# Two token stages and the query stage written out by units, in a kernel of two layers

## The edit

- `mamba` keeps the first normalisation's rstd in RSTD. The token stage of layer 0 works out its scale from it for all 32 tiles, and takes no statistics of X.
- `ffn_tokens` is written out over eight units; the normalised tokens are written straight to XF, layer 1 turns X itself, the turned tokens are evacuated once, into XNT, and the logits gather in two PSUM banks and are copied out in two halves.
- `qkv` is written out over eight units; TensorE turns X itself; the query scale is multiplied into the weights; ScalarE makes the first and second bf16 part, VectorE the rests and the third part. Its weights are loaded at the start of the experts stage of layer 0, into constants that are no longer used. QA and KA become one tensor, ROWS; its constant rows come in two loads. Of the 48 first row copies SyncE sends 32 and GpSimd 16.
- In attention the first maxima are sent before the row copies of the second slot.
- Barriers and semaphore clearing stand behind pairs of stages (tokens and route, query stage and attention). The Blocks of experts, query stage and attention leave out GpSimd's drain.

```diff
 # mamba, ln_power
-                nc.gpsimd.tensor_tensor(MV[:, p, :, 1:2], MV[:, p, :, 1:2],
-                                        k.POWER[:, 0:TT].unsqueeze(2), ALU.pow).then_inc(s_lrs[p], 1)
+                nc.gpsimd.tensor_tensor(k.RSTD[:, bass.ds(16 * p + 2 * j, TT)], MV[:, p, :, 1], k.POWER[:, 0:TT],
+                                        ALU.pow).then_inc(s_lrs[p], 1)
 # ffn_tokens
+                pool.wait_ge(s_var, 1)
+                for g in range(NT // 8):
+                    v = VAR[:, 8 * g:8 * g + 8]
+                    nc.gpsimd.tensor_tensor(v, v, k.POWER[:, 0:8], ALU.pow).then_inc(s_rstd, 1)
...
+                link(nc.vector.tensor_tensor(VAR[:], k.RSTD[:], k.RSTD[:], ALU.mult))
+                nc.vector.tensor_scalar(VAR[:], VAR[:], -EPS, 1.0 + EPS, ALU.mult, ALU.add).then_inc(s_var, 1)
+                for u in range(UNITS):
+                    dve.wait_ge(s_rstd, u // 2 + 1)
+                    if u >= SLOTS:
+                        dve.wait_ge(s_xf, u - SLOTS + 1)
                     for t in range(4):
                         last = nc.vector.scalar_tensor_tensor(
+                            XW[:, u % SLOTS, t], X[:, 4 * u + t, :], VAR[:, 4 * u + t:4 * u + t + 1], k.cf("lnw"),
+                            ALU.mult, ALU.mult)
+                    last.then_inc(s_xw, 1)
+                    dve.wait_ge(s_xw, u + 1)
+                    nc.vector.tensor_tensor(unit(tokens, u), XW[:, u % SLOTS],
+                                            k.cf("lnb").unsqueeze(1).broadcast_to((P, 4, D)), ALU.add).then_inc(s_xf, 1)
+            for half in range(2):
+                dve.wait_ge(s_lg, half + 1)
+                at = NT // 2 * half
+                nc.vector.tensor_copy(k.LOG[:, :, at:at + NT // 2],
+                                      logit(at, NT // 2).rearrange("p (n e) -> p e n", e=NE))
...
+            for u in range(UNITS):
+                act.wait_ge(s_tr, u + 1)
+                nc.scalar.activation(k.XNT[:, 512 * u:512 * u + 512], tbank(u), ACT.Copy).then_inc(s_kept, 1)
...
+            def logits(u):
+                pe.wait_ge(s_kept, u + 1)
+                for t in range(4):
+                    n = 4 * u + t
+                    last = nc.tensor.matmul(logit(n), k.XNT[:, P * n:P * n + P], router, start=True, stop=True)
...
+            for u in range(UNITS):
+                if norm:
+                    pe.wait_ge(s_xf, u + 1)
+                if u >= BANKS:
+                    pe.wait_ge(s_kept, u - BANKS + 1)
+                for t in range(4):
+                    last = nc.tensor.transpose(tbank(u, P * t, P * t + P), unit(tokens, u)[:, t, :], k.c("ident"))
+                last.then_inc(s_tr, 1)
+                if u:
+                    logits(u - 1)
 # experts
-    with nc.Block() as block:
+    with nc.Block(no_gpsimd_drain=True) as block:
         @block.sync
         def _(sp):
+            if layer == 0:
+                load_projections(sp, dram, k)
 # qkv
+            for hh in range(2):
+                sp.dma_start(k.RW[HROWS * hh + BROW:HROWS * hh + HROWS], dram["rows"][hh]).then_inc(s_b, 16)
+            sp.wait_ge(s_b, 32)
+            sp.wait_ge(s_p2[0], 1)
+            copy_rows(sp, k, 0, 0, range(len(PAIRS)), k.s_rows[0])
+            copy_rows(sp, k, 1, 0, range(2), k.s_rows[1])
...
             load_experts(sp, dram, k, 1)
+            sp.wait_ge(s_more, 48)
...
             nc.gpsimd.memset(k.VX[:], 1.0).then_inc(s_one, 1)
+            pool.wait_ge(s_b, 32)
+            pool.wait_ge(s_p2[0], 1)
+            copy_rows(pool, k, 1, 0, range(2, len(PAIRS)), k.s_rows_too)
...
+            for u in range(UNITS):      # VectorE
+                rest(u)
+                values(u)
+                if u == 0:
+                    third(0)
+                elif u > 1:
+                    third(u - 1)
+            third(UNITS - 1)
...
+            for u in range(UNITS):      # ScalarE
+                if u + 1 < UNITS:
+                    turned(u + 1)
+                first(u)
+                if u == 0:
+                    second(0)
+                elif u > 1:
+                    second(u - 1)
+            second(UNITS - 1)
...
+            for u in range(UNITS):      # TensorE
+                if u + 1 < UNITS:
+                    turned(u + 1)
+                projected(u)
 # attention
-    with nc.Block() as block:
+    with nc.Block(no_gpsimd_drain=True) as block:
...
-            for p in slots:
-                copy_rows(sp, k, p, 1, on_sync, s_q[p])
+            copy_rows(sp, k, 0, 1, on_sync, s_q[0])
             maxima(0, 0)
+            copy_rows(sp, k, 1, 1, on_sync, s_q[1])
 # staged
-        nc.all_engine_barrier()
-        nc.clear_and_free_semaphores(sems)
-        nc.all_engine_barrier()
+def released(nc, sems):
+
+    nc.clear_and_free_semaphores(sems)
+    nc.all_engine_barrier()
```

More of the change, by code:

```diff
@@ L888, in ffn_tokens, with unit, tbank, logit @@
     router = k.cf("router0" if norm else "router1")
[L889 to L907, removed]
+    BANKS = 4
+    VAR = sb("VAR", [P, NT])
+    XW = sb("XW", [P, SLOTS, 4, D])
+    s_var, s_rstd, s_link = sem("variance"), sem("rstd"), sem("links")
+    s_xw, s_xf, s_tr, s_kept, s_lg = (sem(n) for n in (
+        "tokens_weighted", "tokens", "turned", "turned_kept", "logits"))
+    tokens = k.XF if norm else X
+    def unit(t, u):
+        return t[:, 4 * u:4 * u + 4, :]
+    def tbank(u, a=0, z=512):
+        return ps[:, u % BANKS * 512 + a:u % BANKS * 512 + z]
+    def logit(n, z=1):
+        at = 512 * (BANKS + n // (NT // 2)) + NE * (n % (NT // 2))
+        return ps[:, at:at + NE * z]
     with nc.Block() as block:
@@ L918, in _ @@
         @block.vector
         def _(dve):
-            done = 0
             if norm:
[L923 to L950, removed]
+                link = Links(dve, s_link)
@@ L954, in normed @@
[L954 to L965, removed]
@@ L986, in _ @@
         @block.tensor
         def _(pe):
[L988 to L1005, removed]
+            def logits(u):
[3 more added lines that the diff above has]
+                    last = nc.tensor.matmul(logit(n), k.XNT[:, P * n:P * n + P], router, start=True, stop=True)
+                if u % (UNITS // 2) == UNITS // 2 - 1:
+                    last.then_inc(s_lg, 1)
@@ L1008, in route @@
+            for u in range(UNITS):
[8 more added lines that the diff above has]
+                    logits(u - 1)
+            logits(UNITS - 1)
 def route(nc, sb, ps, sem, k, layer, choices):
@@ L1382, in qkv @@
[L1382 to L1385, removed]
+    WQ, SCALES, BQ = k.c("earlier"), k.c("later"), k.c("slot")
+    BV = WQ[:, 3 * D:4 * D]
+    slots = range(SLOTS)
+    s_one, s_bq = sem("ones_set"), sem("weights_scaled")
+    s_b, s_more = sem("row_consts_loaded"), sem("attn_consts_loaded")
     def two(name):
         return [sem(f"{name}{p}") for p in slots]
-    s_x, s_tr, s_xt, s_qk, s_v, s_qf, s_vx, s_parts = (two(n) for n in (
-        "a_tokens", "a_turned", "a_turned_kept", "qk_psum", "v_psum", "qk_kept", "v_kept", "qk_parts"))
+    s_tr, s_xt, s_qk, s_v, s_p0, s_rest, s_vx, s_p1, s_p2 = (two(n) for n in (
+        "a_turned", "a_turned_kept", "qk_psum", "v_psum", "qk_first_part", "qk_rest", "v_kept", "qk_second_part",
+        "qk_third_part"))
@@ L1413, in _ @@
             load_experts(sp, dram, k, 1)
-            sp.wait_ge(s_b[1], 16 * (2 * SLOTS + 3))
+            sp.wait_ge(s_more, 48)
         @block.gpsimd
@@ L1418, in _, with rest @@
             nc.gpsimd.memset(k.VX[:], 1.0).then_inc(s_one, 1)
-            with pool.Fori(0, turns) as j:
-                for p in slots:
-                    pool.wait_ge(s_tr[p], j + 1)
-                    nc.gpsimd.tensor_copy(XS4[:, p], k.X[:, bass.ds((turns * p + j) * 4, 4), :]).then_inc(s_x[p], 1)
+            pool.wait_ge(s_b, 32)
+            pool.wait_ge(s_p2[0], 1)
+            copy_rows(pool, k, 1, 0, range(2, len(PAIRS)), k.s_rows_too)
         @block.vector
         def _(dve):
-            dve.wait_ge(s_w, 48)
+            def rest(u):
+                p, n = u % 2, u // 2
+                if n:
+                    dve.wait_ge(s_p2[p], n)
+                for i in range(2):
+                    dve.wait_ge(s_p0[p], 2 * n + i + 1)
+                    last = nc.vector.scalar_tensor_tensor(QF[:, p, i], bank(p, 1 + i), BQ[:, i:i + 1],
+                                                          k.QK[:, i, 0, cols(u)], ALU.add, ALU.subtract)
+                last.then_inc(s_rest[p], 1)
@@ new lines, in third, with values @@
+            def third(u):
+                p, n = u % 2, u // 2
+                dve.wait_ge(s_p1[p], n + 1)
+                dve.wait_ge(s_rest[p], n + 1)
+                nc.vector.tensor_tensor(k.QK[:, :, 2, cols(u)], QF[:, p], k.QK[:, :, 1, cols(u)],
+                                        ALU.subtract).then_inc(s_p2[p], 1)
+            def values(u):
+                p, n = u % 2, u // 2
+                dve.wait_ge(s_v[p], n + 1)
```

(131 more changed lines are left out.)

80 lines of the change are left out of this document (39 added, 41 removed).

## The program it belongs to

```python
x = _layernorm(x + _L0_attn_ref(x, ...))   # mamba2 with a memory
x = _layernorm(x + _L0_ffn_ref(x, ...))    # one expert of 8 per token, and a shared one
x = _layernorm(x + _L1_attn_ref(x, ...))   # 16 heads, distance bias
x = _layernorm(x + _L1_ffn_ref(x, ...))    # two experts of 8 per token, and a shared one

# _L0_ffn_ref begins
normed = (x - mu) * rsqrt(var + EPS) * ln_w + ln_b
xf = normed.reshape(-1, 128)
logits = xf @ router_w                      # 128 x 8
# _L1_ffn_ref begins
scores_aE = x_aD @ router_DE                # no normalisation of its own
# _L1_attn_ref begins
qkv = x @ W_qkv + b_qkv                     # 128 x 384
```

## The kernel as it stood

| what | us |
|---|---|
| median of 3 runs (lowest, highest) | 1189.59 (1188.99, 1192.87) |
| the profiled execution, its own time | 1188.47 |
| its span | 1186.7 |
| mean granted clock of TensorE | 0.873 |
| first normalisation's last X ends / first work of the token stage, layer 0 | 358.5 / 360.52 |
| last logits copied / first work of route | 404.7 / 406.03 |
| experts of layer 0, last X ends / first work of the query stage | 572.1 / 576.77 |
| query stage, last of VectorE ends / last issue of SyncE ends | 623.0 / 628.4 |
| first matmul of attention | 630.12 |
| attention, last X ends / first work of the token stage, layer 1 | 905.6 / 912.97 |
| its last logits copied / first work of route | 934.65 / 935.94 |
| one VectorE tensor_tensor of 128x512 from SBUF (L1216) | 0.68 |

### Its profile

The page is one execution under the profiler, slowest core; times in us unless marked ns, Lnnn a source line. Parts: engine busy times, 40 slices in busy tenths (PEclk is TensorE's granted clock), DMA queues, the critical chain, the costliest instruction groups (busy, mean ns, idle before and its releaser), DMA issues. The chain is left out here.

```text
span 1186.7 us, 24827 instructions
## 1 busy us (share of the span) xinstructions
PE 900.6 (76%) x8184; PEld 653.1 (55%) x8185; DVE 750.6 (63%) x2052; ACT 501.1 (42%) x1092; POOL 478.1 (40%) x657
## 2 busy tenths in 40 slices
PE   1589999999982578991364888888885668999950
PEld 1577888888752445661243555555553535666730
DVE  6368989988847544554294777777751455555545
ACT  0345554544421221442450666666663222343414
POOL 3111222211122064454305466667421057777652
PEclk9789999999955589996685999999997579999985
DMA  7060000000000012323527144444200012333514
GB/s 272 0 269 1 1 0 0 0 0 0 0 0 1 0 40 57 78 58 88 140 68 183 31 57 57 57 56 53 36 4 1 1 34 69 88 104 90 151 55 123
DMA packets 71270, 68.91 MB, mean 58 GB/s; under 512 B 12000, under 2 KB 63200, under 8 KB 70176
## 3 DMA queue, kind: packets, MB, share of 16 engines
q1 hardware_dynamic: 58912, 48.20, 16.6%
q0 software_dynamic: 12288, 19.78, 6.7%
HBM read 30.69 MB, written 24.23 MB: 46 GB/s over the span
## 5 line engine op out<-in xcount | busy, mean ns | idle before, releaser
L1668 DVE TENSOR_REDUCE attention_MXA<-ps 128x4 f32<-128x1024 f32 x128 | 154.8, 1222 | 58.2 <-PE ps L1820 57.8
L1735 ACT ACTIVATE XNT<-ps 128x512 f32<-128x512 f32 x256 | 140.8, 596 | 81.1 <-PE ps L1823 79.7
L1192 POOL DMA_INDIRECT by_token<-experts_ZS,experts_ID x120 | 116.1, 967 | 77.7 <-DVE experts_ZS L1260 43.5
L1186 POOL DMA_INDIRECT sorted<-experts_ZS,POS x96 | 94.8, 988 | 128.1 <-DVE experts_ZS L1216 101.5
L1811 PE MATMUL ps<-KA_rows,QA 50*128 50x256 bf16 x512 | 105.5, 286 | 21.3 <-PEq L1936 13.6
L1345 PE MATMUL ps<-W,experts_XGT 128*128 x240 | 108.6, 606 | 0.0
L1815 PE MATMUL ps<-QA,KA_rows 53*128 53x256 bf16 x512 | 101.1, 275 | 1.6 <-DMA QA<-attention_MTA 0.9
L1296 ACT ACTIVATE experts_SG<-ps 128x256 f32<-128x256 f32 x120 | 46.0, 383 | 129.8 <-PE ps L1345 129.8
L1820 PE MATMUL ps<-SI,DL 64*128 64x64 bf16 x1024 | 97.7, 195 | 0.0
L1823 PE MATMUL ps<-SI,DL 64*128 64x64 bf16 x1024 | 93.6, 190 | 0.0
L1820 PEld LDWEIGHTS ps<-SI,DL 64*128 64x128 bf16 x1024 | 86.4, 99 | 5.8
(11 more groups left out here) (304 smaller groups left out, 2264.8 us busy)
## 6 DMA issues: line engine op xcount, KB each, us to landing
sorted<-Z SPq DMA_DIRECT2D x3, 2580.0 KB, 15.2
experts_XG<-sorted SPq DMA_DIRECT2D x120, 64.5 KB
W<-w SPq DMA_DIRECT2D x2, 2304.0 KB, 9.8
experts_ZS<-by_token SPq DMA_DIRECT2D x8, 512.0 KB, 6.5
QA<-QK SPq DMA_DIRECT2D x108, 32.0 KB
KA_rows<-QK SPq DMA_DIRECT2D x108, 32.0 KB
QA<-QK POOLq DMA_DIRECT2D x84, 32.0 KB, 4.1
KA_rows<-QK POOLq DMA_DIRECT2D x84, 32.0 KB, 4.3
```

The costliest lines, as they stand in the source:

```text
L1186: nc.gpsimd.indirect_dma_start(out=xs[c], out_offset=bass.IndirectOffsetOnAxis(ap=k.POS[:, c, n:n + 1], axis=0), in_=ZS[c][:, n], in_offse ...
L1192: nc.gpsimd.indirect_dma_start(out=ys[c], out_offset=bass.IndirectOffsetOnAxis(ap=ID[:, g:g + 1], axis=0), in_=OG[:, g % RING, 0:D], in_of ...
L1668: nc.vector.tensor_reduce(MX[:, p].rearrange("p t (b a) -> p b t a", b=2)[:, :, :, m], ps[:, 1024 * (m % 2):1024 * (m % 2) + 1024].rearran ...
L1735: nc.scalar.activation(PR[:, h // 4 % 2, other % 4], bank(1, h), ACT.Exp, scale=BASE[other % 2]).then_inc(s_ex, 1)
```

## Measured

Faster: a run takes 4.3% less time than it did.

| | us |
|---|---|
| kernel before, median of 4 runs | 1190.53 (1188.99 to 1192.87) |
| kernel after, median of 4 runs | 1139.32 (1136.15 to 1140.79) |
| ratio, with its 95% interval | 0.957 (0.9548 to 0.9591) |
| spans of the two profiled executions | 1186.7, 1136.3 |

A forecast was written before the change was run, and what follows sets the result against it. The prediction held that no single engine's throughput bounds the three changed stretches: statistics before tokens, SyncE's row copies, the gap after attention. Savings of 19 + 19.5 + 1.5 + 4 + 2 = 46 us gave 1143 us, range 1134 to 1155.

The forecast's parts named there:

- The token stage of layer 0: First token stage: statistics go, first unit starts near 363, TensorE sets 2.5 us per unit, one barrier less; 19 us saved.
- The query stage with the gap ahead of it: Query stage: SyncE sends 32 copies, GpSimd 16, from near 584 to near 609; attention starts near 610.5; 19.5 us saved.
- The gaps: Behind attention: the 7.4 us gap loses 3 to 5 us without GpSimd's drain, 4 in the sum.
- The second token stage: Layer 1 token stage: stays bound by TensorE at the low clock, 8 x 2.5 us; 2 us saved.
- Attention: In attention: first maxima sent ahead of twelve copies save 1.5 us; attention itself otherwise keeps its pace.
- The rival: Attention's 275 us: closer-packed stages lower the clock from 0.9 to about 0.7, some 55 us back, 1200 us; slower 0.02.

## Looking back

### Why the prediction was right, and where its terms were off

The forecast was 1143 us (1134 to 1155) by a sum of 46 us less; measured were 1139.3 us, 51 less. The main cause of the outcome is that three stretches lost what set their end. Put back alone, into the kernel after, the old token stages cost 19.4 us, the 16 copies on SyncE 11.7 and GpSimd's drains 8.3: 39 of the 51 us. The old order of copies in attention cost 2.6, which is inside the noise of the medians. The rest of the change (fewer barriers, weights loaded earlier, the query stage's arithmetic written out) was not put back alone. The total hides part of what the terms missed: two stretches were forecast 3.7 us too high in sum, and the others 8.1 us too low.

- **The token stage of layer 0, 20.5 us of the gain, forecast 19.** The step was: no statistics, so the first unit starts 4.5 us after the last X of the stage before, then TensorE at the low clock sets 2.5 us per unit. The pace was 2.46 us at a granted clock of 0.50, and the first unit started after 3.7 us. With both token stages as before, the kernel took 1158.7 us, 19.4 more, and the stage of layer 0 19.0 us more. With the statistics alone put back into the written-out stage it took 7.9 us more in the profiled execution (4.0 by the medians); so of the 19.0 us, 7.9 are the statistics and, by subtraction, 11.1 the form. Of these 4.8 lie ahead of the first unit (it starts 14.8 us after the stage's first work in loops, 10.0 written out), where the loops waited for all four powers (the last one runs until 372.84, the first unit starts at 373.59), and 6.3 behind it, where TensorE ran dry for 3.36 us between two loop turns, among other waits. The parts of the form were not tried one by one.
- **The query stage with the gap ahead of it, 16.7 us, forecast 19.5.** The step was that SyncE's queue of copies at 0.7 us each ends the stage and that 16 copies on GpSimd shorten it. This held: with all 48 copies on SyncE the kernel took 1151.0 us, 11.7 more, and attention started 10.3 us later within its stretch, at 0.71 us per copy (attention itself was 3.2 us longer there, as GpSimd began its own copies late). Off were both ends of the queue. Counted from the last X of the experts, the copies began after 13.5 us and not 11.9. The forecast named nothing that would hold them; what did was the second load of constant rows, which landed 11.3 us after its issue, 0.02 us before the first copy and 1.6 us after the first unit's values were ready. In the five other kernels that have it the same load landed 10.8 to 12.2 us after its issue, and the first copy followed 0.02 us later. And 2.6 us and not 1.5 passed between the last issue and attention, as SyncE waited until 591.49 for the landing of a load that it had issued behind the copies. The arithmetic, forecast to end with the queue, ended 4.4 us ahead of it. One issue is small beside its transfer here, 0.71 us for a copy of 32 KB, where the 16 of GpSimd landed 2.3 us after their start at the median. But the issues add up: 48 of them took 34.02 us with all on SyncE, and set the stage's end.
- **The gaps, 6.4 us behind attention (forecast 4, at most 5) and 2.9 at the end (forecast none).** The step was that leaving out GpSimd's drain shortens the gap behind a Block whose GpSimd started transfers. The drain was rightly found: in the kernel before it ran 5.0 us beyond the last X of attention (904.9 to 910.6, the last X ends at 905.57). But leaving it out is not enough. The drains put back cost 8.3 us (1147.6 us), while the same edit made alone in the kernel before made that kernel slower, 1198.4 us beside 1192.1, since its separate barrier ahead of the clearing drains again, for 5.5 to 9.2 us and later. Gaps and end together are 20.0 us with both, 29.6 with the barrier alone, 18.1 with the drain alone, 7.9 with neither. That the change took out the barrier as well is what made the gap shrink, and the forecast of this gap did not count it. It also had no term for the end of the kernel, where the same pair stood.
- **The second token stage, 2.2 us, forecast 2.** TensorE was busy for 20.07 of 20.40 us at a granted clock of 0.50, as forecast, and the gain is 1.3 us in the stage and a barrier less.
- **Attention, 0.6 us, forecast 1.5.** Sending the first maxima ahead of twelve copies was worth 4.1 us there (278.9 us with the old order, 274.8 in the kernel after, 273.8 to 274.3 in three more kernels with the new order), more than forecast, but 3.5 us that the forecast did not have were lost in the same stretch. A part shows in turns of 15.57 to 15.62 us, from one attention_MTA<-ps of ScalarE to the next, where the kernel before had 15.49 to 15.51: 11 such turns, together 1.0 us. Two early turns of 15.88 and 16.30 us, for 15.51 and 15.50, make 1.2 us more. With the drains put back the early turns were otherwise (14.19, 15.74 and 17.87 us, where the kernel after had 15.67, 15.88 and 16.30), so how the opening falls out varies. What makes the steady turns longer, the merged tensor of rows or something else, was not tried and stays open. That this term ended near its forecast is luck: a gain and a loss nearly cancel.

The rival, a lower granted clock in attention from closer-packed stages, did not come: over attention it was 0.95 before and after, 0.50 in the first 27 us and 1.00 from there nearly to its end. Its price of 55 us was 0.2 of attention's 275 us; had all of attention gone with the clock, 0.7 in place of 0.9 would have cost 79, as an estimate from the same 275 us (275 x 0.9 / 0.7 - 275).

### What to carry to other kernels

Where a stage ends with a queue of small transfers, count the issues and not the bytes: at 0.71 us each, 16 issues moved from SyncE to GpSimd were worth 11.7 us here. Look also at what releases the first of them: here a load of constants landed 11.3 us after its issue and held the queue for 1.6 us after the data were ready. Before a unit loop is tuned, look at what runs ahead of its first unit and at what empties the pipeline between turns: here the form of the loops was 11.1 us by subtraction, more than the 7.9 of the statistics themselves. Where GpSimd's drain is taken out of a Block, look at the barrier that follows ahead of the clearing: taking out the first alone left a drain of 5.5 to 9.2 us in the barrier, which at the end of the kernel began 3.7 us behind the last X, where the Block's had begun 3.5 us ahead of it, and cost 6.3 us; with both out the gaps and the end fell from 20.0 us in sum to 7.9.

### What was not expected of the hardware

TensorE stayed at a granted clock of 0.50 through 20.4 us in which it was busy for 20.07, with transposes of 128x128 and products of 128x8. In the experts stage of the kernel before, the first group of 16 large products after 9.29 idle us took 9.83 us, with a granted clock of 0.50 in its first 5.5 us and 1.00 behind them, and the next ones 7.03 at 1.00. Why the clock rose there and not in the token stage is not shown.

GpSimd's drain at the end of a Block ran 5.0 to 9.2 us beyond its last work in the kernel before where GpSimd had started transfers in that Block, although the last of these had landed 22 us earlier or more:

| kernel before | last transfer landed | last work ends | drain ends | beyond |
|---|---|---|---|---|
| behind the experts of layer 0 | 546.7 | 568.91 | 574.9 | 6.0 |
| behind attention | 849.3 | 905.57 | 910.6 | 5.0 |
| at the end | 1152.7 | 1175.54 | 1184.8 | 9.2 |

Behind mamba and the first token stage, in which GpSimd starts none, it ended 0.07 us after the last work (drains of 0.83 us from 357.1 and 1.60 us from 373.0). With the drains of the Blocks in the table alone left out, the kernel before was 6.3 us slower (1198.36 for 1192.08), and the drain of the barrier that follows took 5.5 to 9.2 us: the end behind the last X went from 7.9 to 14.5 us, though the stores landed in 3.3 us at the median in both.
